# A stage of eight experts: the chosen adapter in two-part fp32r, ScalarE writing the high part of the relu, a new order of the decoder's products

**Profile.** How to read it: one execution, slowest core, us unless ns; L and a number is a source line. 1 busy time by engine, 2 the same in 40 slices (tenths; PEclk the granted TensorE clock), 3 DMA queues, 4 the chain that set the end, 5 groups by cost and what they waited for, 6 DMA issues and landing times. The chain is left out here.

```text
span 4146.7 us, 81272 instructions
## 1 busy us (share of the span) xinstructions
PE 3865.5 (93%) x25792; PEld 3381.6 (82%) x25792; DVE 2730.1 (66%) x5826; ACT 2663.0 (64%) x7344; POOL 2141.6 (52%) x2272
## 2 busy tenths in 40 slices
PE   5999999999999969999999999999779999999998
PEld 4888878878888858888888888888668888888887
DVE  5778877877887766777777777777544444444444
ACT  4777777777777745555555555555456666666665
POOL 5566566556556613555555555555534444444443
PEclk9999999999999989999999999999789999999999
DMA  3544544454454434544544544544321111111110
GB/s 107 115 101 91 114 114 91 103 120 95 93 119 107 91 107 112 136 113 109 136 110 111 135 109 117 128 109 123 80 80 38 38 38 39 43 40 38 38 38 33
DMA packets 143957, 379.15 MB, mean 91 GB/s; under 512 B 19924, under 2 KB 24660, under 8 KB 142100
## 3 DMA queue, kind: packets, MB, share of 16 engines
q1 hardware_dynamic: 143908, 378.53, 36.8%
HBM read 126.80 MB, written 50.86 MB: 43 GB/s over the span
## 5 line engine op out<-in xcount | busy, mean ns | idle before, releaser
L1691 DVE TENSOR_TENSOR e_diff<-e_recon_bank,e_xT 128x512 f32<-128x512 f32 x512 | 332.6, 688 | 597.6 <-PE e_recon_bank L47 579.8
L1643 ACT ACTIVATE e_diff<-e_diff,e_dcol 128x256 f32<-128x256 f32 x1024 | 508.5, 498 | 221.4 <-DVE e_diff L1691 221.4
L1023 ACT ACTIVATE r_sT_hi<-r_scores 128x384 fp32r<-128x384 f32 x512 | 252.1, 492 | 470.8 <-DVE r_scores L1132 468.4
L368 ACT ACTIVATE a_prob<-a_scores,a_nmax 128x256 f32<-128x256 f32 x512 | 244.5, 478 | 305.7 <-DVE a_nmax L455 302.2
L304 POOL TENSOR_TENSOR a_rstd<-a_var,a_power 128x16 f32<-128x16 f32 x128 | 386.5, 3019 | 10.0
L1141 DVE TENSOR_TENSOR r_sT_lo<-r_scores,r_sT_hi 128x384 fp32r<-128x384 f32 x512 | 282.2, 551 | 163.2 <-ACT r_sT_hi L1023 163.1
L45 PE MATMUL a_proj<-a_w_hi,a_xt_hi 128*128 128x512 f32 x768 | 323.7, 422 | 68.2 <-DVE a_w_lo L555 32.5
L1606 POOL TENSOR_TENSOR e_h_hi<-e_h,e_ones 128x256 fp32r<-128x256 f32 x256 | 159.3, 622 | 418.7 <-ACT e_h L1636 418.7
L1132 DVE TENSOR_TENSOR r_scores<-r_scores,r_mtab 128x256 f32<-128x256 f32 x512 | 218.2, 426 | 184.7 <-PE r_scores L1296 184.6
L469 DVE TENSOR_TENSOR a_pT_lo<-a_probT,a_pT_hi 128x384 fp32r<-128x384 f32 x512 | 282.4, 551 | 79.5 <-ACT a_pT_hi L375 79.5
L45 PE MATMUL e_recon_bank<-e_h_hi,e_dec_hi 128*128 128x256 f32 x1024 | 294.9, 288 | 34.5 <-POOL e_h_lo L1608 34.4
(11 more groups left out here) (227 smaller groups left out, 13946.1 us busy)
## 6 DMA issues: line engine op xcount, KB each, us to landing
a_stack<-a_qkT SPq DMA_DIRECT2D x384, 256.0 KB, 5.1
r_stack<-r_qkT SPq DMA_DIRECT2D x384, 256.0 KB, 4.3
r_xbuf<-x SPq DMA_DIRECT2D x65, 512.0 KB, 7.1
a_xt_raw<-xT SPq DMA_DIRECT2D x33, 512.0 KB, 7.7
r_ct_raw<-ctxT SPq DMA_DIRECT2D x33, 512.0 KB, 4.8
a_xtok<-x SPq DMA_DIRECT2D x32, 512.0 KB, 8.3
x<-a_x_sb SPq DMA_DIRECT2D x32, 512.0 KB, 5.8
x<-r_xbuf SPq DMA_DIRECT2D x32, 512.0 KB, 3.1
```

Of the source, the lines that this page charges most:

```text
L368: act.activation(prob[:, slot, 0:2 * P], SB[slot % 2][:, 0:2 * P], ACT.Exp, bias=nmax[:, slot, 1:2], accum_out=den[:, par, 1, h:h + 1])
L1023: act.activation(sT_hi[:, k], SB[k][:, 0:3 * P], ACT.Copy).then_inc(s_shi, 1)
L1643: last = act.activation(diff[:, k, c * T:(c + 1) * T], diff[:, k, c * T:(c + 1) * T], ACT.Square, bias=dcol[:, at:at + 1], accum_out=sq[:, ...
L1691: dve.tensor_tensor(diff[:, k], RB[k][:], xT[:, par, 2 * k:2 * k + 2].rearrange("p c t -> p (c t)"), ALU.subtract).then_inc(s_diff, 1)
```

**Starting point.**

| quantity | value |
|---|---|
| median of 3 runs | 4147.27 us |
| profiled execution, its own time | 4148.49 us |
| its span in the trace | 4146.7 us |
| TensorE busy in 3400 to 3600 us (all of it in the changed stage) | 195.55 us of 200 |
| ScalarE, VectorE, GpSimd busy in the same stretch | 130.49, 88.42, 87.31 us |
| granted TensorE clock in that stretch | 1.00 |
| first up product of two sequences in a row starts at | 3604.76 and 3638.93 us |

**Reference program.**

```python
base  = x @ W_base + b_base                                   # 512 x 512
h     = relu(x @ W_enc[n] + b_enc[n])                         # n = 0..7, 512 x 128
recon = h @ W_dec[n] + b_dec[n]                               # 128 x 512
n*    = argmin_n mean((recon_n - x)**2);  a = connected_idx[n*]
mid   = relu(x @ W_down[a] + b_down[a])                       # 512 x 64
y     = layernorm(x + base + mid @ W_up[a] + b_up[a])         # 64 x 512
```

**Change tried.** The chosen adapter's matrices are loaded as fp32 and split on chip by VectorE. The down matrix is laid out twice side by side, so its product fills 128 partitions and is made by the same three-matmul product as the encoder (12 matmuls of 256 columns a sequence). The up matrix is laid out twice on the partitions, and once again for a second part, in a transfer of 128 by 1024 numbers, so that two fp32r matmuls of 512 columns per half of the tokens hold all the parts. ScalarE writes the relu's high part itself from the bank, ahead of the full relu; GpSimd only subtracts. The decoder makes the four products with the hidden high part of one bank first, and then waits for the low part. In the pipeline, the down product moves from slot 4 to 5 and the up product from 5 to 6, the transposes of the next sequence likewise, the statistics of the layer norm and GpSimd's part of them from 6 to 7. Outside this function one semaphore of the attention stage is merged with another, at its start. The diff of `experts` and of the layout of its inputs:

```diff
@@ -1489,8 +1488,13 @@
         down = sb("down", [P, C * RANK + 1])
-        up = sb("up", [RANK + 2, D])
-        mid = sb("mid", [RANK + 2, T])
+        down_hi = sb("down_hi", [P, C, 2 * RANK], F32R)
+        down_lo = sb("down_lo", [P, C, 2 * RANK], F32R)
+        up = sb("up", [P, 2 * D])
+        up_parts = sb("up_parts", [P, 2, D], F32R)
+        mid = sb("mid", [RANK, T])
+        mid_hi = sb("mid_hi", [2 * RANK, T], F32R)
+        mid_lo = sb("mid_lo", [2 * RANK, T], F32R)
         stats = sb("stats", [P, 2, 6])
@@ -1514,7 +1518,6 @@
         s_xT = sem("x_turned")
-        s_xf = sem("xT")
         s_xhi = sem("xT_hi")
@@ -1529,6 +1532,8 @@
         s_mid = sem("mid")
+        s_mlo = sem("mid_lo")
+        s_parts = sem("adapter_parts")
         s_out = sem("out")
@@ -1536,7 +1541,7 @@
         s_store = sem("stored")
-        SEL = 9
+        SEL, PARTS = 9, 5
@@ -1580,7 +1585,7 @@
                     sp.dma_start(down[:], w_down[bass.ds(a, 1)].rearrange("o p e -> p (o e)")).then_inc(s_ad, 16)
-                    sp.dma_start(up[:], w_up[bass.ds(a, 1)].rearrange("o r d -> r (o d)")).then_inc(s_ad, 16)
+                    sp.dma_start(up[:], w_up[bass.ds(a, 1)].rearrange("o p d -> p (o d)")).then_inc(s_ad, 16)
                     sp.wait_ge(s_ln, 2 * i + 2)
@@ -1590,7 +1595,8 @@
         def _(pool):
-            for k, (to, value) in enumerate(((power[:], -0.5), (eps[:], EPS), (ones[:], 1.0), (mid[RANK:RANK + 2], 1.0))):
+            for k, (to, value) in enumerate(((power[:], -0.5), (eps[:], EPS), (ones[:], 1.0),
+                                             (mid_lo[RANK:2 * RANK].bitcast(F32), 1.0))):
                 pool.memset(to, value).then_inc(s_one, 1)
@@ -1601,11 +1607,13 @@
-            def hidden_parts(e, n):
+            def hidden_lo(e, n):
                 pool.wait_ge(s_h, e + 1)
-                pool.tensor_tensor(h_hi[:, n % 2], h[:, n % 2], ones[:].broadcast_to([P, T]), ALU.mult).then_inc(s_hhi, 1)
-                pool.wait_ge(s_hhi, e + 1)
                 pool.tensor_tensor(h_lo[:, n % 2], h[:, n % 2], h_hi[:, n % 2].bitcast(F32), ALU.subtract).then_inc(s_hlo, 1)
+            def middle_lo(hj, par):
+                pool.wait_ge(s_mid, 2 * hj + par + 1)
+                pool.tensor_tensor(mid_lo[0:RANK], mid[:], mid_hi[0:RANK].bitcast(F32), ALU.subtract).then_inc(s_mlo, 1)
@@ -1617,10 +1625,12 @@
                     if here:
-                        hidden_parts(N * (2 * hj + par) + s, s)
-                    if proj and s in (4, 5):
-                        x_lo(*after(hj, par), s - 4)
-                    if prev and s == 6:
+                        hidden_lo(N * (2 * hj + par) + s, s)
+                    if prev and s == 5:
+                        middle_lo(*before(hj, par))
+                    if proj and s in (5, 6):
+                        x_lo(*after(hj, par), s - 5)
+                    if prev and s == 7:
                         row_rstd(*before(hj, par), 0)
@@ -1633,6 +1643,7 @@
                 act.wait_ge(s_enc, e + 1)
+                act.activation(h_hi[:, n % 2], EB[n % 2][:, 0:T], ACT.Relu, bias=ecol[:, n:n + 1]).then_inc(s_hhi, 1)
                 act.activation(h[:, n % 2], EB[n % 2][:, 0:T], ACT.Relu, bias=ecol[:, n:n + 1]).then_inc(s_h, 1)
@@ -1649,25 +1660,27 @@
                 turned = XB[:].rearrange("p (c t) -> p c t", c=C)
-                act.activation(xT[:, par, :, ts], turned, ACT.Copy).then_inc(s_xf, 1)
+                act.activation(xT[:, par, :, ts], turned, ACT.Copy)
                 act.activation(xT_hi[:, par, :, ts], turned, ACT.Copy).then_inc(s_xhi, 1)
...
                 act.wait_ge(s_down, m + 1)
-                act.activation(mid[0:RANK], MB[0:RANK, 0:T], ACT.Relu, bias=down[0:RANK, C * RANK:C * RANK + 1]).then_inc(s_mid, 1)
+                bias = down[:, C * RANK:C * RANK + 1]
+                act.activation(mid_hi[:], MB[:, 0:T], ACT.Relu, bias=bias)
+                act.activation(mid[:], MB[0:RANK, 0:T], ACT.Relu, bias=bias[0:RANK]).then_inc(s_mid, 1)
...
                 i = 2 * hj + par
-                for s in range(N if here else 5):
+                for s in range(N if here else 6):
                     if here:
...
                         squares(N * i + s - 1, par if s else 1 - par, (s - 1) % N)
-                    if proj and s in (4, 5):
-                        x_copies(*after(hj, par), s - 4)
-                    if prev and s == 4:
+                    if prev and s == 5:
                         middle(*before(hj, par))
+                    if proj and s in (5, 6):
+                        x_copies(*after(hj, par), s - 5)
@@ -1712,6 +1725,25 @@
+            def adapter_hi(hj, par):
+                at = PARTS * (2 * hj + par)
+                dve.wait_ge(s_ad, 32 * (2 * hj + par + 1))
+                dve.tensor_copy(down_hi[:].rearrange("p c (k r) -> p c k r", k=2),
+                                down[:, 0:C * RANK].rearrange("p (c r) -> p c r", c=C).unsqueeze(2).broadcast_to([P, C, 2, RANK])).then_inc(s_parts, 1)
+                dve.tensor_copy(up_parts[:], up[:].rearrange("p (k d) -> p k d", k=2)).then_inc(s_parts, 1)
+                dve.wait_ge(s_parts, at + 1)
+                dve.tensor_tensor(down_lo[:].rearrange("p c (k r) -> p c k r", k=2),
+                                  down[:, 0:C * RANK].rearrange("p (c r) -> p c r", c=C).unsqueeze(2).broadcast_to([P, C, 2, RANK]),
+                                  down_hi[:].bitcast(F32).rearrange("p c (k r) -> p c k r", k=2), ALU.subtract).then_inc(s_parts, 1)
+            def adapter_lo(hj, par):
+                dve.wait_ge(s_parts, PARTS * (2 * hj + par) + 2)
+                for rows, k in ((slice(RANK, P), 0), (slice(3 * P // 4, P), 1)):
+                    dve.tensor_tensor(up_parts[rows, k], up[rows, k * D:(k + 1) * D], up_parts[rows, k].bitcast(F32),
+                                      ALU.subtract).then_inc(s_parts, 1)
             def statistics(hj, par, t):
@@ -1736,10 +1768,13 @@
                             select(*b)
-                        if s == 6:
+                        if s == 3:
+                            adapter_hi(*b)
+                        if s == 4:
+                            adapter_lo(*b)
+                        if s == 7:
                             statistics(*b, 0)
                             statistics(*b, 1)
-                        if s == 7:
                             finish(*b, 0)
@@ -1781,14 +1816,21 @@
             def decode(e, n, guard):
-                pe.wait_ge(s_hlo, e + 1)
+                hi, lo = h_hi[:, n % 2], h_lo[:, n % 2]
                 for k in range(2):
+                    if k == 0:
+                        pe.wait_ge(s_hhi, e + 1)
                     if guard:
                         pe.wait_ge(s_diff, 2 * e - 1 + k)
-                    for c in range(2):
-                        ds = slice((2 * k + c) * P, (2 * k + c + 1) * P)
-                        last = split_product(pe, RB[k][:, c * T:(c + 1) * T], [(dec_hi[:, n, ds], dec_lo[:, n, ds])],
-                                             [(h_hi[:, n % 2], h_lo[:, n % 2])])
+                    halves = [(RB[k][:, c * T:(c + 1) * T], slice((2 * k + c) * P, (2 * k + c + 1) * P)) for c in range(2)]
+                    for c, (out, ds) in enumerate(halves):
+                        pe.matmul(out, dec_hi[:, n, ds], hi, start=c == 0, stop=False, skip_group_check=True)
+                        pe.matmul(out, dec_lo[:, n, ds], hi, start=False, stop=False, skip_group_check=True)
+                    if k == 0:
+                        pe.wait_ge(s_hlo, e + 1)
+                    for c, (out, ds) in enumerate(halves):
+                        last = pe.matmul(out, dec_hi[:, n, ds], lo, start=False, stop=c == 1, skip_group_check=True)
                     last.then_inc(s_dec, 1)
@@ -1805,19 +1847,22 @@
                 m = 2 * hj + par
-                pe.wait_ge(s_ad, 32 * (m + 1))
-                for c in range(C):
-                    last = pe.matmul(MB[0:RANK, 0:T], down[:, c * RANK:(c + 1) * RANK], xT[:, par, c], start=c == 0, stop=c == C - 1)
-                last.then_inc(s_down, 1)
+                pe.wait_ge(s_parts, PARTS * m + 3)
+                split_product(pe, MB[:, 0:T], [(down_hi[:, c], down_lo[:, c]) for c in range(C)],
+                              [(xT_hi[:, par, c], xT_lo[:, par, c]) for c in range(C)]).then_inc(s_down, 1)
...
             def go_up(hj, par, t):
-                pe.wait_ge(s_mid, 2 * hj + par + 1)
-                pe.matmul(OB[t][:], mid[:, t * P:(t + 1) * P], up[:], start=False, stop=True, skip_group_check=True).then_inc(s_out, 1)
+                ts = slice(t * P, (t + 1) * P)
+                if t == 0:
+                    pe.wait_ge(s_parts, PARTS * (2 * hj + par + 1))
+                    pe.wait_ge(s_mlo, 2 * hj + par + 1)
+                pe.matmul(OB[t][:], mid_hi[:, ts], up_parts[:, 0], start=False, stop=False, skip_group_check=True)
```

(25 more changed lines are left out.)

**Predicted.** It took TensorE to set the pace, busy 195.55 of 200 us at granted clock 1.00. 4147 - 42 (adapter's products) + 10 (stalls) + 3 (last sequence) = 4118 us, range 4088 to 4144 in 8 of 10 cases.

**Outcome.** The kernel now needs 0.98% less time.

The changed kernel took 4106.99 us (median of 4 runs, 4106.35 to 4107.93) against 4147.81 us for the kernel before in the same comparison: ratio 0.9902, 95% interval 0.9884 to 0.9919, 41 us less. The forecast was 4118 us in a range of 4088 to 4144.

What follows compares the result with a forecast made beforehand.

Steps and rivals of the forecast that it cites:

- The adapter's products: Down and up products on TensorE: 1.44 and 0.96 us instead of 1.94 and 1.88, perhaps 1.3 less a sequence, 42 us.
- The stalls: TensorE's stalls change place: about as much stalling as before plus 0.3 us a sequence, 10 us in all.
- the stop of 0.88 us in slot 7: Before the change, the decoder started 0.88 us after the matmul before it, held by GpSimd's low part.
- VectorE's queue: Statistics, GpSimd's rstd and final scaling follow in one slot, ahead of the subtraction freeing the decoder's bank; no separate size.
- The strongest way to slower: Next sequence's parts, made later, hold next slot 0 by 2 us a sequence beyond old stalls: 4169 us; slower 0.09.
- The last sequence: Its open chain also holds the splitting and the larger load: about 3 us more.

**Why the prediction came out near the time, and where it was wrong.**

**Main cause.** TensorE sets the pace of the changed stage, and the adapter's two products cost it 1.28 us a sequence less: 32 x 1.28 = 41 us, the whole measured difference (4147.81 to 4106.99 us). With these products alone put back to plain fp32, the kernel took 4142.95 us, against 4142.69 us for the kernel before on the same chip: ratio 1.000. The rest of the change sums to zero, and that zero is two large effects. ScalarE writing the relu's high part and the decoder making its high products first (together the relu part below), built alone into the kernel before, gave 51 us (4090.98 us, ratio 0.9876). The moved pieces took that back: the adapter's products, the next sequence's transposes and the layer norm's statistics come one slot later, a slot being the encoding of one expert and the decoding of the one before. Relu part and moved slots together, without the split adapter, are the 4142.95 us above. With everything changed but those slots, the kernel took 4068.34 us, ratio 0.9808, 0.95% or about 39 us below the whole change. The effects are not independent: in the old slots, beside the relu part, the split adapter brought about 28 us (0.9876 to 0.9808), as the other matmuls started 0.002 us further apart there; why is open.

**The adapter's products.** The forecast was 42 us from matmul spacing: 1.94 and 1.88 us before, 1.44 and 0.96 after. Between starts they took 1.87 and 1.72 us before, about 1.37 and 0.93 after. This step was right: 1.28 us a sequence against the 1.3 of the forecast. The Trainium skill, "FP8 and Floating Point Precision", section "TensorE Precision Notes", says that true fp32 goes through the array in four passes. The trace agrees: the old down product's four matmuls of 256 columns took 1.87 us, 0.47 each, 4.1 times the 0.114 us between fp32r matmuls of that width. The two up matmuls of 512 columns took 0.86 us each, 3.7 times the 0.23 us of the fp32r ones. Twelve fp32r matmuls of 256 columns, 1.37 us, are still cheaper than four fp32 ones.

**The stalls.** The prediction said that TensorE's stalls would change place and cost 0.3 us a sequence more, 10 us in all; no row gave this size. The change of place held: before, TensorE stopped ahead of the decoding of expert 7, and after it stops ahead of the next sequence's first encoding. The amount is the step that failed. Encoder and decoder with their waits took 23.92 us a sequence before and 23.87 after. The 10 us that were added for it are most of the 11 us between 4118 and 4107. That the stalls came out the same is luck: a gain and a loss that the prediction did not size met at nothing. It also placed the stop of 0.88 us in slot 7; it is the decoding of expert 7, which lies in slot 0 of the next sequence.

What it missed is how large the parts of this sum are. The relu part alone, in the kernel before, takes away all of TensorE's waits, and with the restarts 1.7 us a sequence (23.92 to 22.21): it cuts GpSimd's 0.62 us out of the way to the low part and lets high products run meanwhile. With ScalarE's high part but the decoder's old order the kernel took 4116.13 us, 31 of the 51 us. The new slots bring the waits back, at the border of two sequences: 1.6 us a sequence without the split adapter (22.21 to 23.83) and 1.3 with it (22.58 to 23.87). The next sequence's x is split a slot later, and its first encoding waits 0.76 us for it. Behind that stands VectorE: its normalizing now runs in one slot, ahead of the subtraction that frees the decoder's bank. With half of that x copied earlier on ScalarE, the first wait vanished, the second took its place (24.3 us in 29 sequences), and the time did not fall (4111.32 us). VectorE's queue was named in the prediction as the new wait; in the changed kernel it is hidden behind the wait for x. No run moved the statistics alone, so the share of each moved piece is open.

**The strongest way to slower.** As the strongest way to a slower kernel the prediction named a wait of the next sequence's first encoding for its x, at 2 us a sequence on top of the old stalls. This wait came, at 0.76 us, and in place of the old stalls, which the relu part alone takes away.

**The last sequence.** The prediction put 3 us on the last sequence, which nothing overlaps any more, for the splitting and the larger load. From its loss sums to the end it took 21.35 us against 18.26, 3.1 more. The path was right: in the trace after, the load of the up matrix, in the chain that ended last, took 4.25 us from issue to landing, VectorE's splitting of the parts 1.64 us behind it, and the down product began 9.29 us behind the loss sums, against 7.79 before. The size owes something to luck. TensorE stood idle for 1.86 us ahead of that down product, and at its end and in the up product the granted clock was 0.50, the lower of its two levels (1.2 GHz). With everything changed but the slots, load and splitting were on the path too, but the load took 3.12 us, TensorE stood idle for 0.60 us there, the clock was 1.00 (2.4 GHz) in both products, and the same stretch took 19.10 us.

**What to carry to other kernels.**

When one change shortens a chain and moves pieces of a pipeline, its sum can hide both: here a gain of 51 us and a loss of about as much lay in a net of nothing, and only building the parts apart showed it. Where an engine is busy 98% of a stage, its small waits and the restarts after them are still worth counting from the distances between starts: with the relu's high part by ScalarE and the high products first, two long gaps of 0.82 and 0.29 us a sequence went, and with them 1.7 us in all. A piece put one slot later needs a look at everything that must be done before the next round begins.

**What was not expected of the hardware.**

TensorE's matmuls of 256 columns start either about 0.113 or about 0.118 us apart, for whole groups at a time, at a granted clock of 1.00 in both. In the kernel after, ten distances in a row took 1.13 us from 3576.03 us on and 1.18 us from 3584.65 us on. What sets it was not tried.

In this trace VectorE's cost went by elements per partition and by kind, not by partitions: the subtraction took 690 ns for 64x512 and 688 ns for 32x512, as 685 ns for 128x512, while the cast of 128x1024 took 687 ns. The Trainium skill, "VectorE: DVE Perf Modes", section "The perf-mode tier table (the rule you actually need)", has fp32 copies in SBUF at twice the rate of operations on two tensors; the trace agrees, with twice the elements in the same time.
